# Moving one quarter of the output projection to the head of the step, and the second norm's turn into its bank

## The diff under test

Quarter 0 of the output projection of unit t-2 is made at the start of step t, directly ahead of quarter 1, and no longer in the middle of step t-1. This leaves `o_ps` free in the middle of the step, between the gelu that reads the projection and the next projection; the second norm's two turns, its statistics, its normalisation and the activation that writes `state_t` now use `o_ps` and not `m0`. The first of the two turns moves ahead of the third hidden quarter (`first_feed_forward(t - 3, 2)`) and waits for the projection's gelu (`y1_ready`) where it waited for the fourth hidden quarter. The second feed-forward no longer waits for `state_t_ready`; quarter 0 of the projection does. The arithmetic is the same.

```diff
--- before.py
+++ after.py
@@ -1549,6 +1549,8 @@
                 pe.wait_ge(c["att_ready"], 4 * u + q + 2)
                 if q == 0:
                     pe.wait_ge(c["y1_ready"], u + 1)
+                    if u >= 3:
+                        pe.wait_ge(c["state_t_ready"], u - 3 + 2 + PER)
                 pe.wait_ge(wo_in[q], 16 * layer_of(u) + 16)
                 for chunk in (2 * q, 2 * q + 1):
                     last = pe.matmul(o_ps[:], wo[:, chunk, :], feat_q[:, s, chunk, :], start=(chunk == 0), stop=(chunk == NC - 1),
@@ -1567,12 +1569,10 @@
                 pe.matmul(bank[:], w1_hi[:, cols], x1_lo[:], start=False, stop=False)
                 pe.matmul(bank[:], w1_lo[:, cols], x1_hi[:], start=False, stop=True).then_inc(c["w1_filled"], 1)
 
-            def second_feed_forward(u, follows):
+            def second_feed_forward(u):
 
                 pe.wait_ge(c["hid_ready"], 4 * u + 5)
                 pe.wait_ge(c["w2_in"], 16 * layer_of(u) + 17)
-                if follows:
-                    pe.wait_ge(c["state_t_ready"], u - 1 + 2 + PER)
                 for j in range(NF):
                     last = pe.matmul(m0[:], w2[:, j, :], hid[:, j, :], start=(j == 0), stop=(j == NF - 1))
                 last.then_inc(c["w2_filled"], 1)
@@ -1588,6 +1588,7 @@
                 opens = opening is not None or at == 0
                 bias_step = 4 * layer_of(t) + 2
                 if C:
+                    project(t - 2, s, 0)
                     project(t - 2, s, 1)
                 if Dn:
                     pe.wait_ge(c["n1_ready"], 4 * (t - 3) + 5)
@@ -1625,19 +1626,16 @@
                     values(t, s, 0, 0)
                     keys(t, s, 1)
                     queries(t, s, 1)
+                if E:
+                    pe.wait_ge(c["z2_ready"], t - 4 + 2)
+                    pe.wait_ge(c["y1_ready"], min(t - 2, UNITS - 1) + 2)
+                    turn(o_ps, y2, c["z2_turned"])
                 if Dn:
                     first_feed_forward(t - 3, 2)
                 if A:
                     values(t, s, 0, 1)
                 if Dn:
                     first_feed_forward(t - 3, 3)
-                if B:
-                    project(t - 1, r, 0)
-                if E:
-                    pe.wait_ge(c["z2_ready"], t - 4 + 2)
-                    if Dn:
-                        pe.wait_ge(c["hid_ready"], 4 * (t - 3) + 5)
-                    turn(m0, y2, c["z2_turned"])
                 if A:
                     if opens:
                         pe.wait_ge(c["b3_ready"], bias_step + 2)
@@ -1654,11 +1652,11 @@
                     keys(t, s, 2)
                 if E:
                     pe.wait_ge(c["n2_ready"], 4 * (t - 4) + 5)
-                    turn(m0, y2, c["n2_turned"])
+                    turn(o_ps, y2, c["n2_turned"])
                 if A:
                     values(t, s, 1, 1)
                 if Dn:
-                    second_feed_forward(t - 3, E)
+                    second_feed_forward(t - 3)
                 if A:
                     if opens:
                         pe.wait_ge(c["b3_ready"], bias_step + 3)
@@ -1782,7 +1780,7 @@
                     exp_queries(t, 2)
                 if E:
                     act.wait_ge(c["n2_turned"], t - 4 + 2)
-                    act.activation(g["state_t"][:, bass.ds(place_of(t - 4), 1), :], m0[:].unsqueeze(1), ACT.Identity,
+                    act.activation(g["state_t"][:, bass.ds(place_of(t - 4), 1), :], o_ps[:].unsqueeze(1), ACT.Identity,
                                    bias=param(t - 4, 9), scale=param(t - 4, 8)).then_inc(c["state_t_ready"], 1)
                 if A:
                     exp_keys(t, 2)
@@ -1957,7 +1955,7 @@
                     swap(closing, KEYS, 1)
                     swap(closing, QUERIES, 1)
                 if E:
-                    layernorm_stats(t - 4, 1, m0, c["z2_turned"], c["bn2_done"], c["stats2_ready"])
+                    layernorm_stats(t - 4, 1, o_ps, c["z2_turned"], c["bn2_done"], c["stats2_ready"])
                 if C:
                     dve.wait_ge(c["y1_ready"], t - 2 + 2)
                     dve.tensor_tensor(y1[:].unsqueeze(1), y1[:].unsqueeze(1), g["state_t"][:, bass.ds(place_of(t - 2), 1), :],
@@ -1965,7 +1963,7 @@
                 if A:
                     values(t, s, 1, 0)
                 if E:
-                    normalise(t - 4, 1, m0, y2, c["rstd2_ready"], c["n2_ready"])
+                    normalise(t - 4, 1, o_ps, y2, c["rstd2_ready"], c["n2_ready"])
                 if C:
                     layernorm_stats(t - 2, 0, m1, c["z1_turned"], c["bn1_done"], c["stats1_ready"])
                 if A:
```

## The program it belongs to

```python
for i in range(8):                      # 16 heads of 64, so 1024 channels
    residual = x
    Q = elu(x @ Wq[i] + bq[i]) + 1
    K = elu(x @ Wk[i] + bk[i]) + 1
    V = x @ Wv[i] + bv[i]
    KV, sumK = (K * V).sum(tokens), K.sum(tokens)
    Z = 1 / (Q * sumK + 1e-06)
    att = Q * KV * Z
    y = gelu(att @ Wo[i] + bo[i])                   # output projection
    x = layer_norm(y + residual) * ln1_s[i] + ln1_b[i]
    residual = x
    h = gelu(x @ W1[i] + b1[i])                     # first feed-forward, 512 wide
    h = gelu(h @ W2[i] + b2[i])                     # second feed-forward
    x = layer_norm(h + residual) * ln2_s[i] + ln2_b[i]
```

## The kernel as it stood

| | |
|---|---|
| median of 3 runs | 3348.28 us |
| the profiled execution | 3335.85 us |
| its span | 3334.1 us |
| PE busy | 3009.8 us (90%) |
| PEld busy | 1983.6 us (59%) |
| DVE busy | 2779.0 us (83%) |
| ACT busy | 2464.2 us (74%) |
| POOL busy | 590.2 us (18%) |

### Its profile

The page is one execution under the profiler, slowest core; times in us unless marked ns, Lnnn a source line. Parts: engine busy times, 40 slices in busy tenths (PEclk is TensorE's granted clock), DMA queues, the critical chain, the costliest instruction groups (busy, mean ns, idle before and its releaser), DMA issues. The chain is left out here.

```text
span 3334.1 us, 49450 instructions
## 1 busy us (share of the span) xinstructions
PE 3009.8 (90%) x14448; PEld 1983.6 (59%) x14448; DVE 2779.0 (83%) x11011; ACT 2464.2 (74%) x4579; POOL 590.2 (18%) x715
## 2 busy tenths in 40 slices
PE   7999998282899999999999999999999999999669
PEld 5777776271566666566666656656666666666344
DVE  6878786854689999999999999998989999998456
ACT  6878786132588888888888888888788788888435
POOL 0000001275011111111111111111211211211124
PEclk9999998595899999999999999999999999999859
DMA  1000000323000000000000000000000000000000
GB/s 55 1 1 1 1 0 7 108 37 90 1 1 1 7 26 1 3 31 1 1 7 26 1 4 29 1 1 7 26 1 7 26 1 2 15 1 1 0 1 26
DMA packets 35120, 46.39 MB, mean 14 GB/s; under 512 B 5768, under 2 KB 26304, under 8 KB 34880
## 3 DMA queue, kind: packets, MB, share of 16 engines
q1 hardware_dynamic: 29248, 39.47, 3.6%
q0 software_dynamic: 5632, 4.20, 1.0%
HBM read 35.16 MB, written 8.49 MB: 13 GB/s over the span
## 5 line engine op out<-in xcount | busy, mean ns | idle before, releaser
L1880 DVE TENSOR_SCALAR t_feat_q<-t_recip,t_neg_mean 128x256 f32<-128x256 f32 x1024 | 385.9, 439 | 130.8 <-ACT t_recip L1723 130.7
L1554 PE MATMUL t_o_ps<-t_feat_q,t_wo 128*128 128x512 f32 x1024 | 474.1, 596 | 2.7 <-DVE t_feat_q L1880 2.7
L1715 ACT ACTIVATE t_recip<-t_feat_q,t_z_scale 128x256 f32<-128x256 f32 x1024 | 434.7, 498 | 3.5 <-DVE t_feat_q L1880 2.7
L1701 ACT ACTIVATE t_exp_k<-t_k_ps 128x1024 f32<-128x1024 f32 x256 | 259.4, 1013 | 232.1 <-PE t_k_ps L1528 232.1
L1843 DVE CUSTOM_DVE_ANT_0 t_junk<-t_v_ps,t_feat_k 128x256 f32<-128x256 f32 x1024 | 390.6, 419 | 8.0 <-PE t_v_ps L1528 7.9
L1833 DVE SCALAR_TENSOR_TENSOR t_feat_k<-t_exp_k,t_k_ps 128x256 f32<-128x256 f32 x1024 | 369.0, 416 | 22.1 <-ACT t_exp_k L1701 22.1
L1705 ACT ACTIVATE t_exp_q<-t_q_ps 128x1024 f32<-128x1024 f32 x256 | 261.6, 1022 | 95.4 <-PE t_q_ps L1528 93.0
L1869 DVE SCALAR_TENSOR_TENSOR t_feat_q<-t_exp_q,t_q_ps 128x1024 f32<-128x1024 f32 x256 | 312.7, 1221 | 8.8
L2008 POOL TENSOR_TENSOR t_var_eps<-t_moments,t_ln_eps 128x4 f32<-128x4 f32 x128 | 69.1, 540 | 1301.0 <-DVE t_moments L1891 1301.0
L1554 PEld LDWEIGHTS t_o_ps<-t_feat_q,t_wo 128*128 128x128 f32 x1024 | 194.6, 190 | 176.1 <-issue 155.0
L1526 PE MATMUL t_v_ps<-t_x_hi,t_w_hi 128*128 128x512 f32 x512 | 265.0, 518 | 10.1 <-DVE t_sum_kv L1843 9.1
(11 more groups left out here) (363 smaller groups left out, 7335.7 us busy)
## 6 DMA issues: line engine op xcount, KB each, us to landing
t_raw_w<-in_wq SPq DMA_DIRECT2D x8, 512.0 KB, 3.6
t_raw_w<-in_wk SPq DMA_DIRECT2D x8, 512.0 KB, 5.5
t_raw_w<-in_wv SPq DMA_DIRECT2D x8, 512.0 KB, 6.3
t_wo<-in_wo SPq DMA_DIRECT2D x32, 128.0 KB, 2.2
x<-in_x SPq DMA_DIRECT2D x4, 512.0 KB, 8.7
tokens_dram<-r_hn SPq DMA_DIRECT2D x8, 256.0 KB, 2.3
e_w_raw<-in_fc_w SPq DMA_DIRECT2D x4, 512.0 KB, 4.0
e_w<-in_fc_w SPq DMA_DIRECT2D x4, 512.0 KB, 4.9
```

The lines of the kernel that those rows point to most:

```text
L1554: last = pe.matmul(o_ps[:], wo[:, chunk, :], feat_q[:, s, chunk, :], start=(chunk == 0), stop=(chunk == NC - 1), skip_group_check=True)
L1701: act.activation(exp_k[:], k_ps[:], ACT.Exp, bias=-1.0).then_inc(c["k_exp"], 1)
L1715: last = act.activation(recip[:, q % 2, k * UNIT + n * SEQ:k * UNIT + (n + 1) * SEQ], feat_q[:, s, chunk, cols], ACT.Ln, bias=1.0, scale=z ...
L1880: last = dve.tensor_scalar(feat_q[:, s, chunk, cols], recip[:, q % 2, k * UNIT + n * SEQ:k * UNIT + (n + 1) * SEQ], -1.0, neg_mean[:, s, n ...
```

## On the chip

Slower: a run takes 0.66% more time than it did.

The kernel after took 3359.25 us against 3341.75 us for the one before (medians of 18 runs each, 0.5% apart). The ratio on record, which is taken over all runs and not from the two medians, is 1.0066 with a 95% interval from 1.0047 to 1.0084: 0.7% slower, where 0.8% was forecast. The profiled executions are 3334.1 us and 3352.2 us long, 18.1 us apart.

The account below looks back on a forecast made before the run. The prediction took a loop through the other engines, not TensorE, to bound the step: 1.2 us lost, about 0.6 us returned, some 0.6 us net. At 0.4 us average over some 64 steps: 26 us, 3374 us, range 3335 to 3392 us.

Parts of the forecast that it names:

- short stretch: From the fourth bias matmuls to the next step's first ones: 6.59 us, forecast to become about 7.8 us.
- long stretch: From the first bias matmuls to the fourth: 28.49 us, held by ScalarE's and VectorE's work to the second norm's turn.
- What comes back in the long stretch: Between first and fourth biases: the state wait with some start-up, and earlier statistics; about 0.6 us returned a step.
- the wait for the state and its start-up: Ahead of the second feed-forward: a 0.26 us wait for the state, with some start-up beside it, is returned.
- The other part: At VectorE's statistics: the earlier turn lets them start at once, an estimated 0.2 us returned.
- The sum: Over some 64 steps: 0.6 us an ordinary step, 0.4 us on average, 26 us in all; 3374 us, 0.8% slower.
- the three steps of a layer change: Where VectorE and ScalarE also swap weights: less growth than 0.6 us expected, since the wait for features is longer.
- The rival: Whole step: TensorE's own stream is the limit, about 1 us of each step goes, 3285 us; chance of faster 0.17.

## Looking back

### Why the prediction was right, and where it was off

**The main cause.** The change made the kernel 0.7% slower because it moved 1.7 us of TensorE work, quarter 0 of the projection, from a stretch of the step where TensorE had time to spare into one where it had almost none. With that move alone the ordinary step went from 35.08 to 36.40 us and the kernel took 1.0245 times as long (a part of this is a lower clock in the steps around layer changes). Left out altogether, the same matmuls saved 1.2 us a step at the head (35.89 to 34.69 us) and nothing in the middle (35.08 to 35.09 us). The rest of the change, the second norm's turns in another bank and the first of them earlier, gave 0.5 us a step back.

**How the step is bound.** The prediction cut the step at the bias matmuls that open the key and query banks: a short stretch from the fourth ones to the next first ones, and a long one from there to the fourth. It said that the short stretch was held by keys, exponential and features (6.59 us), with only 0.34 us of recorded idle time to take up new work, and the long one by ScalarE's and VectorE's chain to the second norm's turn. Both hold. With quarter 0 left out of the kernel after, the short stretch fell to 6.69 us and no further, and its biases waited 0.44 us for the features; with quarter 0 taken out of the long stretch of the kernel before, that stretch stayed at 28.51 us. The exponential of the first queries starts 2.03 us after the first biases in both kernels, and the norm's turn 22.57 us after them before and 22.56 us after the change.

**The short stretch** was put at about 7.8 us and measured 7.89 us, alike in the kernel after and in the kernel with the move alone.

**What comes back in the long stretch** was put at 0.6 us and measured 0.49 us. The second feed-forward follows the norm's turn 1.20 us later and no longer 1.62 us, which is the wait for the state and its start-up. The other part, an estimated 0.2 us because VectorE would not wait for the earlier turn, did not come. The wait did go, but its like came up ahead of it. VectorE's timeline, before and after:

```profile
2046.28 0.89 DVE L1887 BATCH_NORM_STATS2 t_stats<-t_m 128x6 f32<-128x128 f32 x4 [0.21 <-PE t_m L1582]
```

```profile
2027.78 0.42 DVE L1841 CUSTOM_DVE_ANT_0 t_junk<-t_v_ps,t_feat_k 128x256 f32<-128x256 f32 x1 [0.20 <-PE t_v_ps L1528]
```

The 0.21 us ahead of the statistics became 0.20 us ahead of a product of values: the turn now stands ahead of the third hidden quarter and of those values in TensorE's list, and the values' matmuls start 14.63 us after the first biases and no longer 14.18 us. So VectorE starts the statistics 18.08 us after the first biases, before 18.09 us. What the turn gained by standing earlier in the in-order list, the work behind it lost.

**The sum.** The prediction took 0.6 us for ordinary steps and 0.4 us on average, 26 us in all. Measured were 0.8 us for an ordinary step and 0.7 us for the three steps of a layer change together: 4.8 us a layer and 39 us over the steps. The mis-sized terms are these: the loss in the short stretch (1.2 us forecast, 1.30 measured) and the return in the long one (0.6 and 0.49), which make the ordinary step 0.8 and not 0.6 us longer, and the three steps of a layer change, for which an average of 0.4 us left about 0.2 us together. The total rose by only 18 us all the same, where 26 were forecast, because of a gain that the prediction had put at nothing. The four steps that empty the pipeline fell from 91.4 to 76.2 us. So the closeness of 0.7% to 0.8% is in part luck: the steps cost half as much again as forecast, and the unforeseen gain made up for it. The gain belongs to the rest of the change, not to the move: with the move alone those steps took 92.0 us; in the kernel after with quarter 0 left out they took 73.8 us, and with the first norm's turn put ahead of the projection 71.5 us. TensorE's waits in that stretch, before:

```profile
PE t_m L1577 <- ACT state_t L1785: 2.9, 3, 1.0
PE t_o_ps L1554 <- DVE t_feat_q L1880: 2.7, 1, 2.7
PE t_m L1582 <- ACT t_hid L1691: 1.7, 2, 0.9
```

None of the three is left after, 7.3 us. TensorE's idle time in the stretch fell from 31.2 to 23.5 us and its busy time from 59.8 to 52.5 us, at a granted clock that rose from 0.79 to 0.89. That the clock rose because idle time went is likely but was not tested. The 3.7 us that the last stretch of the profile gave carry nothing: it holds code that no kernel changed and was between 150 and 177 us long in the six profiles.

**The rival** of the prediction, that TensorE's own stream is the limit and idle time would simply fill, would have given 3285 us. It is refuted: in the kernel before TensorE is busy for 97% of the stack, and still 1.7 us of its work in each step could be taken away without making an ordinary step shorter. The Trainium skill, in Perfetto Trace Analysis under Optimization Strategies, says to "optimize those engines that are blocking the critical path to keep the matmul engine going". The trace agrees for the long stretch: the waits of TensorE that are left there after the change end on VectorE's features (0.98 us in the step shown) and norm (0.41 us). In the short one TensorE no longer waits at its end.

### What to carry to other kernels

In a software pipeline whose engines run in fixed lists, a nearly full engine is not the limit as a whole: cut the step at the points where a chain through the others comes back to it, and ask of each stretch whether the engine or the chain holds it. Work is free where the chain is the longer one, and where it is not it costs all that the idle time there does not take up, even if the sum is the same. Joining matmuls into one run or freeing a bank has to earn more than the place costs; here the place cost 1.3 us a step, and the bank with the earlier turn returned 0.5.

### What the hardware showed that was not expected

Taking quarter 0 out of the middle of the kernel before left the ordinary step at 35.09 us but made steps 0 to 63 longer by 20 us. TensorE's clock fell in short stretches. One of them, in the step from 2177.24 to 2213.57 us of that kernel (length, busy time and count of each engine, granted clock, share and rate of DMA):

```profile
2182.00:2194.00 12.00, 10.99 (x43) 6.85 (x41) 10.90 (x48) 11.86 (x16) 0.00 (x0) 1.00 0.00 0
2196.30:2199.60 3.30, 3.30 (x13) 2.61 (x10) 2.81 (x14) 2.68 (x6) 1.56 (x2) 0.50 0.02 5
2201.00:2213.00 12.00, 11.74 (x47) 6.96 (x45) 11.12 (x40) 7.41 (x13) 2.98 (x3) 1.00 0.00 1
```

and TensorE's timeline there:

```profile
2194.67 0.63 PE L1582 MATMUL t_m<-ident,t_y 128*128 128x128 f32 x4 [1.68 <-ACT t_hid L1689]
...
2196.85 0.63 PE L1527 MATMUL t_q_ps<-t_x_lo,t_w_hi 128*128 128x512 f32 x1
```

A pass that takes 0.40 us elsewhere took 0.63 us, and the next one started 0.43 us later and not 0.23: the lower level, 1.2 GHz, against 2.4 GHz, just after a wait of 1.68 us and while the engine was busy throughout. This step was 36.33 us long; the same step of the kernel before took 35.10. After the first two steps, 21 steps were longer than in the kernel before by over 0.1 us, 20.9 us together, and each of them holds one such stretch. So in a loop held by other engines, taking work from TensorE can cost time.

The wait alone does not bring it. Between 1600 and 2900 us that kernel has 36 waits of this kind; the clock fell 11 times, and its mean was 0.98. In the kernel with quarter 0 moved alone, which has the same wait of 1.69 us, the mean granted clock from 1600 to 2900 us was likewise 0.98, but it fell only in the steps around layer changes, while its ordinary steps ran at full clock (1.00 from 1880 to 1950 us). In the four other kernels the mean was 1.00. The Trainium skill, in TensorE: Matmul & The Clock Gate under What's actually happening, says that the clock is set "based on how busy the PE has been recently"; these rows agree, in that the two kernels with the idle time gathered ahead of the turn are the ones with the lower mean. No kernel here was made to test which idle time it takes.
